# Flamingo cross-attention block with FP4 feed-forward: who divides the raw weights, and in which order the first steps run

### What does this kernel compute?

```python
def fp4_quant_dequant(x):
    xb = x.reshape(shape[:-1] + (shape[-1] // BLOCK, BLOCK))          # BLOCK = 16
    scale = jnp.max(jnp.abs(xb), axis=-1, keepdims=True) / 6.0
    scale = jnp.maximum(scale, jnp.float32(1e-12))
    idx = jnp.searchsorted(_MID, jnp.abs(xb / scale))
    return (_GRID[idx] * jnp.sign(xb / scale) * scale).reshape(shape)

def fp4_linear(x, w):
    return jnp.einsum('bsk,nk->bsn', fp4_quant_dequant(x), fp4_quant_dequant(w))

def xattn(query, key_in, value, group_prob, mask, ...):
    q, k, v = ...                                # projections with bias, 16 heads of 32
    logits = einsum('bhqd,bhkd->bhqk', q, k) / sqrt(32) + (1 - mask) * -1e9
    attn = softmax(logits) * group_prob
    return einsum('bhqk,bhkd->bhqd', attn, v)... @ wo_k + wo_b

x = x + tanh(g_xattn) * xattn(layernorm(x), ctx, ctx, fside, mask, ...)
h = silu(fp4_linear(layernorm(x), w_gate)) * fp4_linear(layernorm(x), w_up)   # 1408 columns
x = x + tanh(g_ffn) * fp4_linear(h, w_down)
```

### What does the change do?

ScalarE copies the raw weights of an item into the order that the rounding wants (`lay`), and VectorE multiplies them in place by the inverse block scales (`value`); GpSimd still divides the first two w_down items and no more. The block maxima of gate and up, their all-partition maximum and their inverses are worked out before the steps. The items take 15 of 16 slots with one between (4 slots to a step), where they took 20. The attention weights are staged in the order q, k, v, o instead of v, o, q, k, and their users wait for their own part. Every engine now has two lists of pieces, one for the four steps ahead of tile 0 and one for the rest; the second is also another order than before. The lists are shown here for ScalarE and TensorE; those of the other three engines change in the same way.

```diff
-        g_scale, g_tmp1 = flat_p[:, 0:GB], flat_p[:, H * P // 2:H * P // 2 + GB]
+        g_scale, g_inv0 = flat_p[:, 0:GB], flat_p[:, GB:2 * GB]
...
-        SLOTS = 5
-        J_MAX, J_PAIR = KT, KT + 5
+        SLOTS = 4
+        J_PAIR = KT + 1
...
-        staged = [("v", wv, flat["x"]), ("o", wo, flat["a"]), ("q", wq, se[:, 0, :]), ("k", wk, se[:, 1, :])]
+        staged = [("q", wq, flat["x"]), ("k", wk, flat["a"]), ("v", wv, se[:, 0, :]), ("o", wo, se[:, 1, :])]
...
-            def over(k, dst, src, inv):
-
-                if k >= 2:
-                    po.wait_ge(wz_step, 4 * k - 6)
-                pool.tensor_tensor(dst, src, inv, ALU.mult).then_inc(wv_ok, 1)
-
             def down(r):
-                over(r, h[:, r % 2, :].rearrange("p (j b) -> p j b", j=BLOCK),
-                     wd32[:, r, :].rearrange("p (b j) -> p j b", j=BLOCK),
-                     d_inv[:, r * HB:(r + 1) * HB].unsqueeze(1).to_broadcast([P, BLOCK, HB]))
-
-            def pair(g):
-
-                over(KT + g, g_v[g % 2].rearrange("p (t j b) -> p t j b", t=2, j=BLOCK),
-                     wgu32(2 * g, 2).rearrange("p (t b j) -> p t j b", t=2, j=BLOCK),
-                     g_inv[:, 2 * g * XB:(2 * g + 2) * XB].rearrange("p (t b) -> p t b", t=2).unsqueeze(2)
-                     .to_broadcast([P, 2, BLOCK, XB]))
+                pool.tensor_tensor(h[:, r, :].rearrange("p (j b) -> p j b", j=BLOCK),
+                                   wd32[:, r, :].rearrange("p (b j) -> p j b", j=BLOCK),
+                                   d_inv[:, r * HB:(r + 1) * HB].unsqueeze(1).to_broadcast([P, BLOCK, HB]), ALU.mult)\
+                    .then_inc(wv_ok, 1)
 
             def low(i):
 
@@ -551,9 +544,11 @@
             all_max(4, 0, 4)
             low(0)
             all_max(5, 6, 7)
+            low(1)
             po.wait_ge(inv_ok, 1)
             down(0); down(1)
-            low(1); low(2); low(3)
+            low(2); low(3)
+            all_max(6, 4, 6)
...
-                def weights(slot):
-
-                    n = job_of(T, slot)
-                    if 0 <= n < KT - 2:
-                        down(n + 2)
-                    elif n == J_PAIR - 2:
-                        all_max(6, 4, 6)
-                    elif n == J_PAIR - 1:
-                        po.wait_ge(inv_ok, 2)
-                        po.wait_ge(w_lo, 2)
-                        pair(0)
-                        po.wait_ge(inv_ok, 3)
-                        pair(1)
-                    elif J_PAIR <= n < J_PAIR + ITEMS - 2:
-                        pair(n - J_PAIR + 2)
...
-                ac.wait_ge(wv_ok, k + 1)
+                if k < 2:
+                    ac.wait_ge(wv_ok, k + 1)
+                else:
+                    ac.wait_ge(wd_ok, k - 1)
                 if k:
                     ac.wait_ge(wz_step, 4 * k - 2)
                 act.activation(a, v, ACT.Abs, scale=MAGIC).then_inc(wa_ok, 1)
+
+            def lay(k):
+
+                if k == KT:
+                    ac.wait_ge(w_lo, 2)
+                elif k == KT + 1:
+                    ac.wait_ge(g_part, 1)
+                else:
+                    ac.wait_ge(wz_step, 4 * (k - 2) + 2)
+                if k < KT:
+                    last = act.activation(h[:, k % 2, :].rearrange("p (j b) -> p j b", j=BLOCK),
+                                          wd32[:, k, :].rearrange("p (b j) -> p j b", j=BLOCK), ACT.Copy)
+                else:
+                    g = k - KT
+                    last = act.activation(g_v[g % 2].rearrange("p (t j b) -> p t j b", t=2, j=BLOCK),
+                                          wgu32(2 * g, 2).rearrange("p (t b j) -> p t j b", t=2, j=BLOCK), ACT.Copy)
+                last.then_inc(lay_ok, 1)
 
             def down_out(r):
                 for gi, (m0, m1) in enumerate(HT_GROUPS):
@@ -695,12 +698,17 @@
                     n = job_of(T, slot)
                     g = n - J_PAIR
                     if 0 <= n < KT:
+                        if n + 2 <= KT:
+                            lay(n + 2)
                         if n + 1 < KT:
                             magnitude(n + 1, ha[:, :], h[:, (n + 1) % 2, :])
                         down_out(n)
                     elif g == -1:
+                        lay(KT + 1)
                         magnitude(KT, ha[:, 0:2 * D], g_v[0])
                     elif g >= 0:
+                        if g + 2 < ITEMS:
+                            lay(KT + g + 2)
                         if g + 1 < ITEMS:
                             magnitude(KT + g + 1, ha[:, 0:2 * D], g_v[(g + 1) % 2])
                         pair_out(g)
...
-                exps(0); prob_out(0); prob_out(1); exps(1); prob_out(2); prob_out(3); hidden_magnitude()
-                queries(); weights(0); weights(1); attention_hi(); silu(0); weights(2); silu(1); silu(2)
-                silu(3); exps(2); weights(3); row_magnitude(); silu(4); rows_hi(); silu(5); context_hi()
-                weights(4); exps(3); keys()
+                if T.begun():
+                    exps(0); exps(1); exps(2); prob_out(0); prob_out(1); weights(0); prob_out(2); prob_out(3)
+                    weights(1); hidden_magnitude(); weights(2); queries(); attention_hi(); silu(0); silu(1)
+                    weights(3); silu(2); silu(3); exps(3); rows_hi(); row_magnitude(); context_hi(); silu(4)
+                    silu(5); keys()
+                else:
+                    exps(0); silu(0); prob_out(0); queries(); prob_out(1); silu(1); hidden_magnitude(); exps(1)
+                    weights(0); prob_out(2); prob_out(3); weights(1); exps(2); attention_hi(); weights(2)
+                    rows_hi(); exps(3); row_magnitude(); context_hi(); silu(2); silu(3); keys(); silu(4)
+                    silu(5); weights(3)
...
+            def pair_maxima(c):
+                n = CH[c] * BLOCK // P * 2
+                ve.wait_ge(gu_in[c], 16 * n)
+                block_max(g_scale[:, c * 4 * XB:(c * 4 + n) * XB], wgu32(4 * c, n))
+
+            pair_maxima(0); pair_maxima(1)
...
+            whole = 4 * XB * FULL
+
+            for c in range(2, NCH):
+                pair_maxima(c)
+            done(vec.tensor_reduce(wmx[:, 0:2], g_scale[:, 0:whole].rearrange("p (c g x) -> p g c x", g=2, c=FULL),
+                                   AX.XY, ALU.max))
+            done(vec.tensor_reduce(wmx[:, 2:4], g_scale[:, whole:].rearrange("p (g x) -> p g x", g=2),
+                                   AX.X, ALU.max))
+            vec.tensor_tensor(wmp[:, 4:6], wmx[:, 0:2], wmx[:, 2:4], ALU.max).then_inc(w_max, 1)
+            ve.wait_ge(w_max, 6)
+            done(vec.tensor_scalar(g_scale, g_scale, 1.0 / 6.0, 1e-12, ALU.mult, ALU.max))
+            done(vec.reciprocal(g_inv0, g_scale))
+
+            def value(k):
+
+                ve.wait_ge(lay_ok, k - 1)
+                if k < KT:
+                    v = h[:, k % 2, :].rearrange("p (j b) -> p j b", j=BLOCK)
+                    inv = d_inv[:, k * HB:(k + 1) * HB].unsqueeze(1).to_broadcast([P, BLOCK, HB])
+                    vec.tensor_tensor(v, v, inv, ALU.mult).then_inc(wd_ok, 1)
+                else:
+                    g = k - KT
+                    v = g_v[g % 2].rearrange("p (t j b) -> p t j b", t=2, j=BLOCK)
+                    inv = g_inv[:, 2 * g * XB:(2 * g + 2) * XB].rearrange("p (t b) -> p t b", t=2)\
+                        .unsqueeze(2).to_broadcast([P, 2, BLOCK, XB])
+                    vec.tensor_tensor(v, v, inv, ALU.mult).then_inc(wd_ok, 1)
...
-            def pair_inverses():
+            def pair_parts():
 
                 ve.wait_ge(wz_step, 4 * KT)
-                done(vec.tensor_reduce(wmx[:, 0:2], g_scale[:, 0:whole].rearrange("p (c g x) -> p g c x", g=2, c=FULL),
-                                       AX.XY, ALU.max))
-                done(vec.tensor_reduce(wmx[:, 2:4], g_scale[:, whole:].rearrange("p (g x) -> p g x", g=2),
-                                       AX.X, ALU.max))
-                vec.tensor_tensor(wmp[:, 4:6], wmx[:, 0:2], wmx[:, 2:4], ALU.max).then_inc(w_max, 1)
-                ve.wait_ge(w_max, 6)
-                inverses(g_scale, g_inv)
-
-            def pair_parts():
-
+                done(vec.tensor_scalar(g_inv, g_inv0, TIE, None, ALU.mult))
+                value(KT)
                 ve.wait_ge(w_all, 3)
...
                     n = job_of(T, slot)
                     if 0 <= n < KT:
                         down(n)
-                    elif J_MAX <= n < J_MAX + 3:
-                        pair_maxima(2 * (n - J_MAX))
-                        pair_maxima(2 * (n - J_MAX) + 1)
-                    elif n == J_PAIR - 2:
-                        pair_inverses()
-                    elif n == J_PAIR - 1:
+                        if n + 2 < KT:
+                            value(n + 2)
+                    elif n == KT:
                         pair_parts()
+                        value(KT + 1)
                     elif n >= 0:
                         pair(n - J_PAIR)
```

(85 more changed lines are left out.)

### Where does the old version spend its time?

One profiled execution on the slowest core, in us unless ns is written; L12 is line 12 of the kernel. 1 busy time (PEld: TensorE's weight loads), 2 busy tenths in 40 slices (PEclk: granted clock), 3 DMA queues, 4 the chain that ended last, 5 costly groups with the idle time before them and its releaser, 6 DMA issues.

```text
span 2339.4 us, 47993 instructions
## 1 busy us (share of the span) xinstructions
PE 2121.5 (91%) x16200; PEld 1255.6 (54%) x16200; DVE 2079.9 (89%) x5458; ACT 1440.0 (62%) x3668; POOL 1082.8 (46%) x877
## 2 busy tenths in 40 slices
PE   0325999999999999999999999999999999999996
PEld 0324556555565555565555555565655555565542
DVE  5977789999999999999999999999999899899994
ACT  2335657666676666666666666675666666666640
POOL 2455544545445554455544545445444445445420
PEclk9956999999999999999999999999999999999998
DMA  7010323323233333333333433333333323333321
GB/s 249 10 21 10 55 59 73 73 59 79 57 77 68 67 72 64 71 71 67 68 68 65 80 56 72 65 71 69 63 74 61 77 57 64 70 71 64 62 46 41
DMA packets 438789, 155.88 MB, mean 67 GB/s; under 512 B 414608, under 2 KB 414608, under 8 KB 438544
## 3 DMA queue, kind: packets, MB, share of 16 engines
q1 hardware_dynamic: 438544, 152.82, 31.5%
HBM read 41.95 MB, written 16.78 MB: 25 GB/s over the span
## 4 chain that ended last, share of the span: by engine, by line
PE 81%; DVE 8%; SPq 4%; issue 3%; ACT 1%; DMA 1%; POOL 1%; DVEq 0%; POOLq 0%; ACTq 0%
PE ps_f L1170 12%; PE ps_f L1172 12%; PE ps_f L1171 12%; PE ps_d L1170 8%; PE ps_d L1171 8%; PE ps_d L1172 8%; PE ps_a L1266 2%; PE ps_p L1170 2%; PE ps_p L1172 2%; PE ps_p L1171 2%; PE ps_s L1244 2%; PE ps_s L1284 2%; PE ps_t L1244 2%; SPq L502 2%; SPq L488 2%
## 5 line engine op out<-in xcount | busy, mean ns | idle before, releaser
L1170 PE MATMUL ps_f<-WGU,xqT 128*128 128x512 f16 (+1 forms) x1536 | 556.2, 362 | 3.6 <-DVE h L1000 3.6
L1172 PE MATMUL ps_f<-WGU,xqT 128*128 128x512 f16 (+1 forms) x1536 | 555.6, 362 | 0.0
L1171 PE MATMUL ps_f<-WGU,xqT 128*128 128x512 f16 (+1 forms) x1536 | 555.5, 362 | 0.0
L594 POOL TENSOR_TENSOR se<-se,rden 128x480 f32<-128x480 f32 x256 | 283.4, 1107 | 383.8 <-DVE rden L1048 355.9
L715 ACT ACTIVATE sg<-ps_f,un 128x256 f32<-128x256 f32 (+1 forms) x384 | 173.0, 456 | 438.3 <-PE ps_f L1172 434.6
L736 ACT ACTIVATE se<-se,nmax 128x120 f32<-128x120 f32 x1024 | 389.8, 384 | 1.5
L627 POOL TENSOR_TENSOR qlo<-p,qhi 128x512 f16<-128x512 f32 x64 | 75.0, 1172 | 524.2 <-ACT qhi L784 524.2
L590 POOL TENSOR_TENSOR se<-se,gp 128x480 f32<-128x480 f32 x256 | 310.8, 1214 | 7.8 <-ACT se L736 7.8
L1170 PE MATMUL ps_d<-WD,ha 128*128 128x512 f16 x704 | 269.1, 382 | 36.3 <-issue 20.6
L1171 PE MATMUL ps_d<-WD,ha 128*128 128x512 f16 x704 | 268.9, 382 | 0.0
L1172 PE MATMUL ps_d<-WD,ha 128*128 128x512 f16 x704 | 268.6, 382 | 0.0
(11 more groups left out here) (181 smaller groups left out, 4912.2 us busy)
## 6 DMA issues: line engine op xcount, KB each, us to landing
xin<-in_x SPq DMA_DIRECT2D x64, 256.0 KB, 2.8
qs<-qhi SPq DMA_DIRECT2D x512, 32.0 KB, 1.9
out_rows<-x SPq DMA_DIRECT2D x64, 256.0 KB, 2.5
qs<-qlo SPq DMA_DIRECT2D x256, 32.0 KB, 1.9
cx<-in_ctx SPq DMA_DIRECT2D x16, 240.0 KB, 3.4
mraw<-in_mask_BxSxS_ik SPq DMA_DIRECT2D x64, 60.0 KB, 1.8
gp<-in_fside_BxSxS SPq DMA_DIRECT2D x64, 60.0 KB, 2.0
ks<-khi SPq DMA_DIRECT2D x128, 30.0 KB, 1.9
```

The lines of the kernel that those rows point to most:

```text
L594: pool.tensor_tensor(e, e, rden[:, r, 4 * u:4 * u + 4].unsqueeze(2) .to_broadcast([P, 4, SK]), ALU.mult).then_inc(pr_ok, 1)
L1170: mm(out_, a[0], b[0], start=first, stop=False)
L1171: mm(out_, a[0], b[1], start=False, stop=False)
L1172: return mm(out_, a[1], b[0], start=False, stop=last)
```

### What were the times without the change?

| what | value |
|---|---|
| time, median of 3 runs | 2334.26 us |
| profiled execution: its own time, its span | 2341.24 us, 2339.4 us |
| PE busy | 2121.5 us (91%) |
| DVE busy | 2079.9 us (89%) |
| ACT busy | 1440.0 us (62%) |
| POOL busy | 1082.8 us (46%) |
| chain that ended last, by engine | PE 81%; DVE 8%; SPq 4%; issue 3% |
| mean granted TensorE clock | 0.971 |

### What did the forecast say?

TensorE was taken to bound the kernel from about 260 us, VectorE's weight rounding mostly before 222. Weights ending at 194 instead of 222 us give 28 us, less idle some 6: 34 in all, so 2300 us, range 2276 to 2328.

### Did it help?

Change in run time: -0.38%.

The changed kernel takes 2326.10 us (median of 14 runs, 2320.48 to 2331.82) against 2335.61 us (median of 14 runs, 2332.24 to 2339.92): ratio 0.9962, 95% interval 0.9952 to 0.9971. That is 9.5 us faster; 34 us were forecast. The profiled execution of the kernel before, at 2341.24 us, lay 5.6 us above its median and that of the changed kernel, at 2326.02 us, on its median, so the two traces alone show a larger difference (span 2339.4 and 2324.2 us) than the medians do.

A forecast was written before the change was run, and what follows sets the result against it.

The forecast's parts named there:

- the changed order of the steady steps: From about 260 us to the end, bound by TensorE: reordering gives back about 1% at most, taken as neutral.
- The strongest way to the other side: Steady steps: TensorE waits 0.7 us more in each of 64 tiles, 45 us against 34 gained, 2345 us; slower 0.10.
- The gain of the rest: Before the steady part: weights end at 194 us instead of 222, 28 us, and some 6 more of idle, 34.
- the start of the rounding: First rounding of the feed-forward weights starts near 66 us instead of 52, as the weights land near 58.
- The maxima and inverses that moved ahead: Gate and up maxima (12.6 us) and inverses (about 8) go ahead of the items, where VectorE partly waits for loads.
- the rounding of the weights: First pass to last, ahead of tile 0: 170 - 37 + 15.7 - 12.6 - 8, from 66 to 194 us.
- VectorE's passes: Four operations of the 15 rounding items fall from 98.6 to 61.6 us at low prices, saving up to 37 us.
- the multiplies: VectorE takes over GpSimd's 13 divisions in the weight rounding, at 11 x 1.15 + 2 x 1.54 = 15.7 us.
- VectorE's idle time in the stretch: In the weight rounding, some of VectorE's waiting for GpSimd's divisions should go, some 6 us added to the 28.
- ScalarE's copies: In the weight rounding, copies at about 1.05 us fit in ScalarE's idle time.
- The reason that was given for the cheaper passes: Rounding passes are dear where GpSimd divides weights; taking 13 divisions of 3.0 to 4.5 us away saves up to 37.
- The pass of 5.38 us: Rounding operation L873 on 1408 columns: 5.38 us where GpSimd is dividing weights, 1.64 elsewhere.

### Why was the prediction wrong?

The forecast was 2300 us, 34 us faster; measured were 9.5 us. **The main cause is the new order of the steady steps, which costs 15.8 us: with the order of the kernel before put back from tile 0 on, and everything else left as changed, the kernel took 2310.34 us instead of 2326.10.** The step of the prediction that failed is "the changed order of the steady steps can give back about 1% there at most, and I take it as neutral".

- Why it failed. The steady part was called bound by TensorE because TensorE is busy 397.89 of 400 us. VectorE is busy 371.45 of 400 there and waits for other engines for 78 us out of 1900 (300 to 2200 us), so a longer operation on it can lengthen the tile too. The new order moves a piece of score maxima away from in front of two scalings of 128 x 32 elements, and the second of them now runs while GpSimd multiplies a softmax piece: 1053 ns in the mean instead of 181, while the first falls from 442 to 189, 0.6 us more in all per tile. Moving this piece alone away in the old order made the kernel 16.0 us slower (2310.34 to 2326.33 us); moving it alone back in the changed kernel made it 10.0 us faster (2326.10 to 2316.14). Some 6 us of the order's cost are in other moves and not explained.
- How it shows per tile. A batch is four tiles. Its shortest tile, timed from one transposing DMA of the rounded rows to the next (in the one looked at VectorE waits for 0.4 us and no more), takes 31.41 us in the median in the kernel before and with the old order put back, 31.83 in the changed kernel, 31.93 with only the piece moved away and 31.35 with only the piece moved back. The last is as short as with the old order, so what is left of the cost lies in other tiles of a batch. Over 64 tiles 15.8 us is a quarter of a microsecond each.
- ScalarE's part of the order is no cause by itself: with it alone put back the kernel took 2339.48 us, 13.4 us more than the changed one.
- The strongest way to the other side was the right one, in which the reordered steps lose time in each tile. I gave it 0.7 us a tile on TensorE; it was 0.25 us, and most of it came from VectorE held behind GpSimd.
- The gain of the rest had the right sign: 25.3 us, where the sum said 34. Of it 19.1 us are there at the first gate product of tile 0 (240.8 to 221.7 us with the old steady order); the other 6 us come later and are not explained.
- The term that was mis-sized is the start of the rounding: 66 us forecast, 74.4 measured, and 8.4 us is about what the gain fell short by. The maxima and inverses that moved ahead were priced as in a stretch without GpSimd. There, GpSimd's subtractions for two projection weights held a maximum of 128 x 2 elements for 3.41 us (0.16 before) and a scaling for 4.35 (0.53 before), 7.1 us in all. With the two subtractions left out the rounding started 6.8 us earlier and the kernel took 2321.63 us.
- That the rounding of the weights would shrink from 171 to 128 us, from the first pass to the last, came within a microsecond (129.1), but by luck. VectorE's passes gave back 32.0 us and not 37, and the multiplies cost 16.8 and not 15.7. VectorE's idle time in the stretch fell by 6.0 us (31.2 to 25.2), about what the sum had added behind the stretch, and made up for it inside. ScalarE's copies did not fit in idle time as forecast: they were priced at 1.05 us and took 1.97 us for 1024 columns and 2.64 for 1408, and VectorE waited 17.6 us for them.
- The reason that was given for the cheaper passes was in large part another. The pass of 5.38 us that was read as held by a division ran beside a subtraction that makes the low half of an attention weight (54.38 to 59.82 us). Of the 32.0 us, 17.1 were saved already in a kernel in which GpSimd still divides and only the order, the slots and the early maxima are changed (98.6 to 81.5 us): the w_down items, which in it start after these subtractions, fell from 40.5 to 20.2 us, and the gate and up items rose from 58.1 to 61.3. Taking the divisions away saves 14.9 us of passes and not 37, and the 16.8 us of multiplies eat that.
- Still the transfer is worth 12.7 us: with the 13 divisions given back to GpSimd and nothing else undone the kernel took 2338.77 us. What it saves in the rounding is waiting of VectorE, 25.2 us instead of 38.5: 8.0 us less for TensorE's scores, whose queries come behind GpSimd's work, and 5.6 us less ahead of the items, 17.6 us for ScalarE's copies instead of 23.2 behind GpSimd's divisions.

### What carries over to other kernels?

A share of 99% for one engine does not make the others free: look for the engine that hardly waits for another, and price each move in its list. Before two lists are reordered, lay the timelines of VectorE and GpSimd side by side, and keep short VectorE operations that scale or combine data in SBUF away from the start of a GpSimd operation; a cheap one can pay the whole length of the other, as a scaling of 0.18 us did here at 1.05 us. When a change is made up of a transfer of work and a new order, measure them apart: here all but the steady order gained 25 us and that order took 16 back.

### What did the runs show of the hardware?

VectorE operations as small as 128 x 2 and 128 x 32 elements were stretched to 3.41 and 1.07 us when they started behind a GpSimd operation, and ended within 0.05 us of it. The same maximum of 128 x 2, started together with GpSimd's subtraction in the kernel in which GpSimd divides, took 0.16 us. Not every operation is held: a reciprocal of 128 x 704 that began at 68.66 us, after GpSimd had finished, took 4.55 us, and in the kernel in which GpSimd divides it took the same 4.55 us (from 65.52 us) beside a subtraction on GpSimd (65.06 to 69.40 us). Score maxima, which read PSUM, took 272 to 274 ns in the mean in every order tried. ScalarE took 1.97 us to copy 128 x 1024 fp32 elements into block order, and 1.05 us for magnitudes of the same size in plain order.
